# Two transformer blocks on eight cores: layer 0's attention by halves of the queries, with 64-row heads and transposing DMAs

**Profiler page.** One profiled execution on the slowest core, in us unless ns is written; L12 is line 12 of the kernel. 1 busy time (PEld: TensorE's weight loads), 2 busy tenths in 40 slices (PEclk: granted clock), 3 DMA queues, 4 the chain that ended last, 5 costly groups with the idle time before them and its releaser, 6 DMA issues.

```text
span 168.8 us, 3896 instructions; the slowest of 8 cores (166.0 to 168.8 us)
## 1 busy us (share of the span) xinstructions
PE 144.1 (85%) x1056; PEld 78.1 (46%) x1070; DVE 113.6 (67%) x353; ACT 86.9 (51%) x172; POOL 71.2 (42%) x139
## 2 busy tenths in 40 slices
PE   6738959969999989999989999899878789788994
PEld 2224733433423344333324645587444445444983
DVE  0497782599997896889762279636687999325551
ACT  3001513435998797976787501434239795741330
POOL 3157699887777777798001211001166000001200
PEclk9978985599999999999999999999999999999999
DMA  3896697510000000000025000000000000000000
GB/s 59 240 238 176 150 222 167 157 48 0 2 2 4 0 0 6 0 0 4 2 46 240 0 0 4 0 0 0 6 0 0 0 0 8 0 4 0 0 4 17
DMA packets 5691, 7.61 MB, mean 45 GB/s; under 512 B 295, under 2 KB 4682, under 8 KB 5441
## 3 DMA queue, kind: packets, MB, share of 16 engines
q1 hardware_dynamic: 5527, 7.30, 16.4%
q10 hardware_dynamic: 144, 0.07, 0.3%
HBM read 7.29 MB, written 0.07 MB: 44 GB/s over the span
## 4 chain that ended last, share of the span: by engine, by line
PE 61%; DVE 13%; issue 13%; ACT 6%; DMA 3%; POOL 1%; DVEq 1%; ACTq 0%; POOLq 0%
PE ps L996 11%; PE ps L986 7%; PE ps L990 7%; PE ps L974 4%; DMA X<-in_x 3%; PE ps L1299 3%; PE ps L1123 3%; PE ps L1270 3%; PE ps L880 2%; PE ps L917 2%; PE ps L910 2%; PE ps L1208 2%; DVE mx L726 2%; PE ps L981 2%; PE ps L1144 2%
## 5 line engine op out<-in xcount | busy, mean ns | idle before, releaser
L726 DVE TENSOR_REDUCE mx<-ps 128x1 f32<-128x512 f32 x64 | 41.7, 683 | 10.9 <-PE ps L986 6.8
L491 ACT ACTIVATE arena<-ps 128x512 f32<-128x512 f32 x64 | 35.8, 605 | 12.7 <-PE ps L990 12.4
L292 POOL TENSOR_TENSOR rstd<-ve,minus_half 128x2 f32<-128x2 f32 (+1 forms) x7 | 4.8, 680 | 53.3 <-DVE ve L561 53.3
L990 PE MATMUL ps<-qmT,kT 128*128 128x512 bf16 x62 | 23.2, 379 | 1.7 <-ACT arena L491 0.8
L996 PE MATMUL ps<-arena,vS 128*32 128x256 f32 (+1 forms) x384 | 23.8, 351 | 0.6 <-ACT arena L510 0.3
L986 PE MATMUL ps<-kT,qT 128*128 128x512 bf16 x57 | 22.5, 408 | 1.4 <-DVE mx L726 1.0
L880 PE MATMUL ps<-warm 128*128 128x512 bf16 x62 | 19.4, 450 | 1.7 <-DVE warm L640 1.6
L417 ACT ACTIVATE hT<-ps,ab_b,ab_a 128x256 f32<-128x256 f32 (+1 forms) x7 | 3.8, 549 | 22.5 <-PE ps L889 11.4
L996 PEld LDWEIGHTS ps<-arena,vS 128*32 128x32 f32 x384 | 9.0, 108 | 11.4 <-issue 10.1
L986 PEld LDWEIGHTS ps<-kT,qT 128*128 128x128 bf16 x64 | 6.3, 101 | 16.2 <-issue 15.1
L464 ACT ACTIVATE kT<-ps 64x512 bf16<-64x512 bf16 x16 | 9.4, 590 | 6.8 <-PE ps L974 6.6
(11 more groups left out here) (173 smaller groups left out, 266.6 us busy)
## 6 DMA issues: line engine op xcount, KB each, us to landing
w<-in_w SPq DMA_DIRECT2D x1, 1296.0 KB, 15.6
w_m<-in_w SPq DMA_DIRECT2D x1, 1152.0 KB, 5.3
w_rest<-in_w_parts SPq DMA_DIRECT2D x1, 919.6 KB
w_m<-in_ada_cols SPq DMA_DIRECT2D x1, 870.0 KB, 9.1
wq_m<-in_wqkv SPq DMA_DIRECT2D x1, 432.0 KB, 7.2
arena<-in_ada_cols SPq DMA_DIRECT2D x1, 290.0 KB, 6.3
X<-in_x SPq DMA_DIRECT2D x2, 144.0 KB, 5.7
arena<-in_ada_gates SPq DMA_DIRECT2D x1, 288.0 KB
```

The source lines that it names most:

```text
L491: act.activation(prob0[:, u, 2 * pp + i % 2, i // 2, :], ps[:, at % NSC0, :], ACT.Exp, scale=1.0 / 3.0).then_inc(q["ex"], 1)
L726: v.reduce_max(mx[:, n % 3, m // 2, m % 2:m % 2 + 1], ps[:, MAX_BANK + at % NMAX0, :], AX.X).then_inc(q["mx"], 1)
L990: return mm(to, kT[:, 2 * n + hh, j * P:(j + 1) * P], qmT[:, n % 2, 0:w], start=True, stop=True)
```

**Timings so far.**

| what | value |
|---|---|
| device time, median of 3 | 171.34 us (171.11 to 171.39) |
| span of the profiled execution, slowest core | 168.8 us |
| busy, PE / DVE / ACT / POOL | 144.1 / 113.6 / 86.9 / 71.2 us |
| busy in 40 to 50 us, PE / DVE / ACT | 9.40 / 10.00 / 9.90 us |
| busy in 50 to 60 us, PE / DVE / ACT | 9.68 / 7.88 / 7.79 us |
| busy in 100 to 110 us, PE / DVE / ACT | 9.14 / 7.31 / 2.47 us |
| TensorE's granted clock, 20 to 30 and 30 to 40 us | 0.72 and 0.77 of full speed |
| the same, from 40 us on | 1.00 |

**Task.**

```python
# x: (2, 512, 144), 16 heads of 9, all float32. Layer 0:
mod = silu(c) @ ada_w + ada_b
sh_msa, sc_msa, g_msa, sh_mlp, sc_mlp, g_mlp = jnp.split(mod, 6, axis=1)
h = modulate(layer_norm(x, ln1_w, ln1_b), sh_msa, sc_msa)
att = softmax(einsum('bhqd,bhkd->bhqk', q, k) * scale)      # q, k, v = h @ wq, h @ wk, h @ wv by heads
out = einsum('bhqk,bhkd->bhqd', att, v)
x = x + g_msa * (out @ wo + wo_b)
h = modulate(layer_norm(x, ln2_w, ln2_b), sh_mlp, sc_mlp)
x = x + g_mlp * (gelu(h @ fc1_w + fc1_b) @ fc2_w + fc2_b)
# Layer 1: the same kind of modulated attention, then 4 experts (144 -> 576 -> 144), the best 2 of each row by a gate,
# weighted by a softmax of their gate logits.
```

**Change tried.** Layer 0's attention is cut into 32 slots instead of 64 steps: a slot is one half of the queries (outer), one pair of heads, one tile of 128 queries. For a slot, TensorE makes both heads' scores (128 by 512 each) with two matmuls of 64 rows each, one head in rows 0 to 63 and the other in rows 64 to 127, so the zero rows go away. VectorE reduces both heads in one instruction, negated, into `nmx`, and writes its two bfloat16 parts with two further operations. The queries with these parts are transposed by a DMA issued by SP, one per slot, instead of by TensorE and a VectorE copy. Six slots later TensorE makes the scores less the maximum from them. The first half's projection, residual, norm and feed-forward block are placed between and behind the slots of the second half. Besides: Silu by one ScalarE instruction, the values evicted by ScalarE instead of VectorE, the gate rows and GpSimd's weight products placed elsewhere, DMA issues in another order, the last copies of outputs and the modulation of the norm's main part on VectorE in places. Layer 1's attention and experts do the same as before. The diff, cut to its core:

```diff
--- before.py
+++ after.py
...
-EXP_LAG = 6
-QM_AT, QM_EV_AT, KQ_AT = 3, 3, 6
...
+NSLOT = U * NPAIR * TU
+LAG = 6
+NGRP = U * NHG
+NQM = 3
+NPROB = 3
+KQ_SLOT = {2: 2, 3: 3, 6: 4, 7: 5, 9: 6, 10: 7}
+PV_SLOT = {11: (0, 0), 12: (0, 2), 15: (1, 0), 16: (1, 2), 19: (2, 0), 20: (2, 2), 23: (3, 0), 24: (3, 2), 29: (4, 0), 30: (4, 2)}
+OT_SLOT = {13: 0, 17: 1, 21: 2, 25: 3, 31: 4}
+OS_AFTER = {6: 0, 10: 1, 14: 2, 18: 3, 24: 4}
+HEADS_SLOT, PROJ_SLOT = 27, 28
+COPY_SLOT, RES_SLOT = 26, 27
+COL_SLOT = 20
...
-        kT = sb("kT", [P, NH, S], bf16)
-        qT = sb("qT", [P, NPAIR, S], bf16)
-        qmT = sb("qmT", [P, 2, S], bf16)
...
+        kqT = sb("kqT", [P, NPAIR, 2, S], bf16)
+        qmT0 = sb("qmT0", [P, NQM, SU], bf16)
...
+        def slot_of(k):
+            return k // (NPAIR * TU), k // TU % NPAIR, k % TU
...
+            for k in range(NSLOT):
+                u, n, j = slot_of(k)
+                hg, pp, _ = pair_of(n)
+                g = k // TU
+                sp.wait_ge(a0["part"], 2 * (k + 1))
+                if g >= NQM:
+                    sp.wait_ge(a0["st"], 4 * (g - NQM + 1))
+                sp.dma_start_transpose(qmT0[:, g % NQM, j * P:(j + 1) * P],
+                                       qk[:, 0, hg, TU * u + j, 2 * pp:2 * pp + 2, :].rearrange("p h c -> p (h c)")).then_inc(qm_in[g % NQM][j], 16)
...
-            kz = kT[:, :, :].rearrange("p (n two) s -> p n two s", two=2)
-            pool.memset(kz[0:PW, :, 1, :].bitcast(fp32), 0.0).then_inc(s["zero_p"], 1)
...
+            for k in range(8, NSLOT):
+                pool.wait_ge(a0["part"], 2 * (k + 1))
+                weights(k - 8)
...
-            act.activation(c_row[:, 1, :], c_row[:, 0, :], ACT.Exp, scale=-1.0).then_inc(s["silu_a"], 1)
...
+            act.activation(silu_row[:, 0:D], c_row[:, :], ACT.Silu).then_inc(s["silu_a"], 1)
...
+            def kq_out0(n):
+                act.wait_ge(a0["kq_tr"], n + 1)
+                act.activation(kqT[:, n, :, :].rearrange("p k c -> p (k c)"), psb[KQ0_BANK[n]], ACT.Copy).then_inc(a0["kq_ev"], 1)
+            for n in range(1, 4):
+                kq_out0(n)
+            for e in range(NSLOT):
+                u, n, cp = slot_of(e)
+                g = e // 4
+                if LAG + e in KQ_SLOT:
+                    kq_out0(KQ_SLOT[LAG + e])
+                if e % 4 == 0 and g >= NPROB:
+                    act.wait_ge(a0["pv"], g - NPROB + 1)
+                for hh in range(2):
+                    v = 2 * e + hh
+                    act.wait_ge(a0["st"], v + 1)
+                    act.activation(prob0[:, g % NPROB, 2 * (n % 2) + hh, 2 * cp:2 * cp + 2, :].rearrange("p c q -> p (c q)"),
+                                   ps[:, EX_BANK + v % NEX, :], ACT.Exp, scale=1.0 / 3.0).then_inc(a0["ex"], 1)
+                if e in OS_AFTER:
+                    o = OS_AFTER[e]
+                    act.wait_ge(a0["pv"], o + 1)
+                    if o >= 2:
+                        act.wait_ge(a0["ot"], o - 1)
+                    act.activation(oS[:, o % 2, :], ps[:, PV_BANK, 0:SU], ACT.Copy).then_inc(a0["os_ev"], 1)
...
+            preload(ACT.Gelu, 3)
+            gelu_out(0)
+            modulate(1, 1)
+            modulate(2, 0)
+            gelu_out(1)
+            preload(ACT.Exp, 4)
+            for t in range(TU):
+                qk_out(1, t)
+            modulate(2, 1)
+            for t in range(TU, T):
+                qk_out(1, t)
...
-                            if is_pair(n):
-                                at = MAX0_OPS * n + m
-                                v.wait_ge(q["mx_mm"], at + 1)
-                                v.reduce_max(mx[:, n % 3, m // 2, m % 2:m % 2 + 1], ps[:, MAX_BANK + at % NMAX0, :], AX.X).then_inc(q["mx"], 1)
-                            if m < len(parts):
-                                parts[m]()
...
+            def max_parts(k):
+                u, n, j = slot_of(k)
                 hg, pp, _ = pair_of(n)
+                qm = qk[:, 0, hg, TU * u + j, 2 * pp:2 * pp + 2, :]
+                v.wait_ge(a0["m_max"], k + 1)
+                v.tensor_copy(qm[:, :, MXC], nmx[:, k, :]).then_inc(a0["part"], 1)
+                v.wait_ge(a0["part"], 2 * k + 1)
+                v.tensor_tensor(qm[:, :, MXC + 1], nmx[:, k, :], qm[:, :, MXC], ALU.subtract).then_inc(a0["part"], 1)
+            for k in range(NSLOT):
+                v.wait_ge(a0["m_mm"], k + 1)
+                b = 2 * (k % 2)
+                v.tensor_reduce(nmx[:, k, :], ps[:, b:b + 2, :], AX.X, ALU.max, negate=True).then_inc(a0["m_max"], 1)
+                max_parts(k)
+                if k in OT_SLOT and OT_SLOT[k] < 4:
+                    outputs0(OT_SLOT[k])
+                if COL_SLOT <= k < COL_SLOT + NMOD:
+                    v.wait_ge(s["ada1_in"], 16)
+                    column(NMOD + k - COL_SLOT)
+                if k == COL_SLOT + NMOD:
+                    modulation(1)
+                if k == COPY_SLOT:
+                    heads_out(0, 2)
+                    last_heads_out(0, 2)
+                if k == RES_SLOT:
+                    residual_proj(0)
+            stats(1, 0)
+            outputs0(4)
+            normalise(1, 0)
+            normalise_parts(1, 0)
+            outputs_copied(5)
+            modulate_main(1, 0)
+            modulated_parts(1, 0)
+            outputs0(5)
+            tail_parts(1, 0)
+            outputs_copied(6)
+            outputs0(6)
+            columns(2)
+            modulation(2)
+            heads_out(1, 3)
+            outputs_copied(7)
+            outputs0(7)
+            last_heads_out(1, 4)
+            residual_ffn(0)
+            tile_sums(2, 0)
+            residual_proj(1)
+            stats(1, 1)
+            residual_ffn(1)
+            tile_sums(2, 1)
+            variances(2, 0)
+            normalise(1, 1)
+            normalise_parts(1, 1)
+            normalise(2, 0)
+            modulated_parts(1, 1)
+            tail_parts(1, 1)
+            tails(2, 0)
+            columns(3)
+            modulation(3)
+            residual_ffn(2)
+            tile_sums(2, 2)
+            tile_variance(2, 2)
+            residual_ffn(3)
+            tile_sums(2, 3)
+            tile_variance(2, 3)
+            variance_eps(2, 1)
+            normalise(2, 1)
+            tails(2, 1)
...
+            transpose_main(0, 1)
...
+            project_values(0)
+            project_values(1)
+            pe.wait_ge(s["qk_ev"], T)
+            pe.wait_ge(s["adag_in"], 32)
+            gate_rows(0)
+            gate_rows(1)
...
+            def max_scores(k):
+                u, n, j = slot_of(k)
+                if k == 0:
+                    pe.wait_ge(a0["k0_ev"], 1)
+                elif n and u == 0 and j == 0:
+                    pe.wait_ge(a0["kq_ev"], n)
+                if k == 1:
+                    pe.wait_ge(s["gates_a"], 2)
+                if k >= 2:
+                    pe.wait_ge(a0["m_max"], k - 1)
+                q0 = (TU * u + j) * P
+                for hh in range(2):
+                    r = slice(PW * hh, PW * (hh + 1))
+                    last = mm(ps[:, 2 * (k % 2) + hh, :], kqT[r, n, 1, q0:q0 + P], kqT[r, n, 0, :], start=True, stop=True,
+                              tile_position=(PW * hh, 0))
+                last.then_inc(a0["m_mm"], 1)
+            def exp_scores(e):
+                u, n, cp = slot_of(e)
+                g = e // TU
+                if cp == 0:
+                    for j in range(TU):
+                        pe.wait_ge(qm_in[g % NQM][j], 16 * (g // NQM + 1))
+                if e == 0:
+                    pe.wait_ge(a0["kq_ev"], 3)
+                if 2 * e + 1 >= NEX:
+                    pe.wait_ge(a0["ex"], 2 * e + 1 - NEX + 1)
+                for c in range(2):
+                    for hh in range(2):
+                        r = slice(PW * hh, PW * (hh + 1))
+                        k0 = (2 * cp + c) * P
+                        last = mm(ps[:, EX_BANK + (2 * e + hh) % NEX, c * SU:(c + 1) * SU], kqT[r, n, 0, k0:k0 + P], qmT0[r, g % NQM, :],
+                                  start=True, stop=True, tile_position=(PW * hh, 0), skip_group_check=True)
+                        if c:
+                            last.then_inc(a0["st"], 1)
+            def head_outputs0(g, cs):
+                hg = g % NHG
+                if cs[0] == 0:
+                    if g == 0:
+                        pe.wait_ge(a0["kq_ev"], NPAIR - 1)
                     else:
+                        pe.wait_ge(a0["on"], 2 * g)
+                    if g == NHG:
+                        pe.wait_ge(s["x_proj"], 1)
+                for c in cs:
+                    if c % 2 == 0:
+                        pe.wait_ge(a0["ex"], 8 * g + 6 + c)
                     for h in range(G4):
+                        last = mm(ps[RG * h:RG * (h + 1), PV_BANK, 0:SU], vS[:, hg, c, h, :], prob0[:, g % NPROB, h, c, :],
```

(190 more changed lines are left out.)

1280 lines of the change are left out of this document (523 added, 757 removed), and 3 rows, old and new, of the table PV_AT.

**After the run.** Change in run time: +15.1%.

The changed kernel takes 197.11 us (median of 4 runs, 196.04 to 198.12) against 171.23 us before on the same chip: 1.151 times as long, with a 95% interval of 1.143 to 1.159, so 25.9 us slower. The range of the prediction ended at 175.5 us.

The account below looks back on a forecast made before the run. VectorE was taken to limit layer 0's loop, ending near 88 us; a 35.5 us chain behind it starts layer 1 near 123.5 us, 2.5 us earlier. With layer 1 unchanged: 168.8 us, range 161 to 175.5 us.

Parts of the forecast that it names:

- VectorE bounds the loop: Layer 0's attention: VectorE becomes the limit, 1.66 us a slot, 53 us for 32, last reduction ending near 88 us.
- late transposing DMAs: Layer 0's attention loop: the first transposing DMAs, queued behind the weight loads, add about 1.5 us.
- The first half's projection, norm and much of its feed-forward block lie under the attention: Behind layer 0's last maximum: the second half's chain takes 35.5 us instead of 44, so layer 1 starts 2.5 us earlier.
- TensorE gets lighter: Layer 0's attention: query transposes go, and 128-row matmuls become 64-row ones that may run in pairs; no time given.
- Layer 1 itself is unchanged: Layer 1, starting near 123.5 us: takes as long as before the change.
- The gate rows and Silu keep the first reduction near 28 us: Start of the kernel: gate rows ahead of the key-part wait and ScalarE's Silu keep the first reduction near 28 us.
- The strongest way to the slower side: Layer 0's loop: slot takes 1.85 us, loop ends near 94 us, time about 174.5 us; slower in all 0.35.

**Why the prediction was wrong.**

The change makes the kernel 25.9 us slower. The largest single cause, by what taking it away gave back, is VectorE's work per slot in layer 0's attention: behind every reduction of 1.22 us stand two dependent operations of 0.17 us that add 0.49 us, 32 times. Before the change there were 16 such operations in the loop instead of 64, with a reduction that needed neither between the two of a pair of heads, and the loop took 52.7 us from first to last reduction instead of 62.2. With most of the two other costs taken away first, writing these parts once for two slots took 10.0 us off the time (185.14 to 175.14 us) and 10.0 us off the loop. The other two costs, together 12.0 us (197.11 to 185.14 us), are GpSimd's unbroken run of products, which held one VectorE operation for 8.47 us, and TensorE's granted clock, which fell to half behind its new idle gaps; they went when each product waited for the one before, GpSimd's last pieces were moved ahead of layer 1 and filler matmuls were put into the gaps. With all of these edits 3.7 us are left (175.14 against 171.47 us on that chip), and the trace has them between the attentions of the two layers (51.7 us from last to first reduction, 47.0 before the change), with 0.9 us won back in the loop. With the fillers alone this middle took 47.8 us, so most of what is left there came with GpSimd's moved pieces.

- VectorE bounds the loop: right. The slot was put at 1.66 us and takes 1.71, and the loop was to end near 88 us after starting near 28. It started at 30.2 and ended at 93.6, so it took 63.4 instead of 60 us. Of the 3.4 us, 1.6 are the slot (32 times 0.05) and 0.9 the small operations slowed beside GpSimd in the first three slots. VectorE also waited 2.6 us inside the loop for TensorE's scores and projection (1.01 us of it in a stretch at half clock), where 1.5 us had been put for late transposing DMAs, which no wait shows. That the loop gets longer was in the sum; it had to be paid back behind it.
- The first half's projection, norm and much of its feed-forward block lie under the attention, so the chain behind the last maximum shrinks from 44 to 35.5 us: this step failed, and with it the direction. From the end of the last reduction (93.6 us) to layer 1's first attention transposes (143.4 us) passed 49.8 us, 14.3 more than forecast. None of the feed-forward block had been done by then: all 20 up-projection matmuls and all 40 of the down-projection still stood behind the last reduction, as in the kernel before, and only the first half's projection and its residual had moved ahead of it. Ten of the up-projection matmuls stand in TensorE's order ahead of the second half's last head outputs, which ended 17.8 us behind the last reduction (111.4 us) instead of 12.0 before (94.1 us); from there to layer 1's transposes passed 32.0 us, as before (32.1). The clock is the part that a run shows: the second half's up-projection took 4.70 us at half clock, and with filler matmuls in the gaps, at full clock, it took 2.54 us, and the 49.8 us became 44.4, the length of the kernel before (44.1). The other 8.9 us over the forecast were not taken apart by a run; that they are the feed-forward work that stayed behind is read from the order of the work alone. The trace shows one more wait there, 3.72 us of ScalarE for its next scores right behind the loop, since TensorE, which works in order, first makes head outputs and waits 2.31 us for VectorE before them.
- TensorE gets lighter, counted as a gain: half right. Two matmuls of 64 rows do run side by side (0.39 us for the pair), and TensorE's busy time in 28 to 94 us fell from 60.5 to 47.7 us. But the idle time it won cost it the clock: 0.79 granted on average in that stretch against 0.95.
- Layer 1 itself is unchanged: wrong by 10.5 us. Its own instructions are unchanged, but GpSimd brought 19 pieces of weight work along that it had done under layer 0's attention before, because it was now held to one piece per slot. Their last eleven ran unbroken beside layer 1's attention. With a wait between nine of them the time fell by 5.7 us, with the work in place, and layer 1 took 44.6 us from its first reduction to the end instead of 51.0; with the pieces moved ahead of it, it took 40.5, as before.
- The gate rows and Silu keep the first reduction near 28 us: off by 2 us. TensorE ran the first projections at half clock (granted 0.51 on average in 10 to 20 us).
- The strongest way to the slower side was named as small operations beside GpSimd or late transposing DMAs, at 174.5 us. The small operations did slow down beside GpSimd, in the first three slots (the first of each two took 0.39 to 0.57 us instead of 0.17), at a cost of 0.9 us; the DMAs landed in 2.2 us (median; 4.5 at most) and no wait for them shows. That the loop did end near 94 us is chance: the slot took 1.71 us and not 1.85, and the start came late. The one held operation lay outside the stage that was looked at, and the clock was in no term of the sum.

On the held operation the Trainium skill has a sentence (GPSIMD Engine Reference, section 1, Specifications): SBUF's interfaces are shared between GpSimd and VectorE, with contention for VectorE's instructions in a two-port mode or with two SBUF inputs. The traces agree: the held operations, 8.47 and 8.39 us, both read two tensors in SBUF, and VectorE's reductions from PSUM took 0.68 us beside the products, whether these were spaced by waits or, before the change, unbroken. On the clock the Trainium skill says (TensorE: Matmul & The Clock Gate, Part 1) that the array gets 1.2 or 2.4 GHz depending on how busy it has recently been; the traces agree, with 0.50 or 1.00 granted and the falls behind the idle gaps at 78 and 116 us.

One thing stays open. Before the change the same eleven products ran unbroken from 71.1 to 79.5 us beside layer 0's attention, and an operation of VectorE with two SBUF inputs that started at 76.98 us, in their midst, took 0.27 us. So an unbroken run does not always hold such an operation, and what decides it was not tried. On the slowest core of the changed kernel and of its edited forms, the operations held for over 1.5 us all began within 0.2 us of the start of the run of products, before or behind it, while the one in the kernel before began 5.9 us into it.

**What to carry to other kernels.**

When one engine bounds a loop, count every dependent small operation on it at its full step (here 0.28 us for four elements), and batch them over iterations before moving work onto that engine. When a sum counts on work that lies under another stage, check in the order of each engine's instructions that it stands ahead of that stage's end; here none of the feed-forward block did. When work is taken from TensorE, look at where it will then idle and at what it does right after: the clock may take back what the columns gave. And follow the work of the engines that don't bound anything: pacing GpSimd in one stage pushed its unbroken products beside another stage, where they held VectorE up for 8.5 us.

**What the runs showed of the hardware that was not expected.**

- A VectorE operation with two inputs in SBUF was held until GpSimd's two-tensor products, which followed each other without a gap, had ended: 8.47 us for eleven, 8.39 us for the same eleven in another place, 1.74 us for two. Semaphore waits between the products, which stretch nine of them from 6.77 to 8.28 us, let it through in 0.16 to 0.29 us. One such operation that began 5.9 us into an unbroken run took 0.27 us.
- Two matmuls of 64 rows by 512 columns on the two halves of the array take 0.39 us together at full clock, about as long as one matmul of 128 rows by 512 took before the change (379 ns in the mean for the scores less the maximum).
- A transposing DMA of 128 by 128 bfloat16 within SBUF lands 2.2 us after its issue, least and median of 32, and 4.5 us at most.
- Filler matmuls in the loop, two in each of the slots without other extra work, cost the loop nothing (61.5 us against 62.2).
